# Selective-scan block with FP4 feed-forward on eight cores: one joined matmul for the two output projections, and a new order behind the scans

### What does this kernel compute?

```
h  = layernorm(x);  h1 = layernorm(h)*g + b;  h2 = h1 + (h1 @ sq_w + sq_b)
u, z = split(h2 @ in_proj);  u = silu(conv(u));  delta, B, C from u
for t: s = exp(delta*A)*s + delta*B*u;  y = (s*C).sum(n) + u*D     # 256 channels, 16 states
y  = (y * silu(z)) @ out_proj_w                                    # 256 -> 128
y  = y * (y @ srw_w + srw_b)                                       # 128 -> 128
x  = x + layernorm(h + res_scale*y)
f  = fp4_linear(silu(fp4_linear(x, w_gate)) * fp4_linear(x, w_up), w_down)   # 128 -> 352 -> 128
out = x + layernorm(f)
# fp4_linear rounds both operands in blocks of 16 to an E2M1 grid
```

### Which lines change?

The projection and its product with srw_w lie side by side in one tile, outboth, so that one matmul with 256 columns per 128 channels gives both; a bias matmul with zeros in its first half opens the bank (piece sb). The piece sr is gone. out_proj_w comes by a transfer of its own. In step numbers (32 or 40 added), the projection of tile 0 moves from 38 to 47, that is behind the last gather (46) and yg of tile 1 (45); its y3 and r from 42 to 46, and so on. The lift of the first quantization (hfM) moves from one ScalarE operation to two VectorE operations, and the two operations behind it read two tensors each.

```diff
...
     h0=(-64, -9), wT=(20,), wTe=(20,), half_w=(-135,), oT=(21,), oTe=(22,), oc=(22,), oce=(24,),
-    yg=(5, 5), ot=(6, 12), y2s=(9, 10), sr=(7, 12), y3=(10, 12), r=(10, 13), mom3=(11, 14), rs3=(6, 14), z1=(14, 16),
-    x1=(15, 14), mom4=(14, 17), rs4=(21, 20), zc=(17, 19), am=(17, 19), rc=(20, 20), sc=(21, 23), xn=(21, 20),
-    hfM=(19, 24), lift=(22, 22), low=(22, 23), hfq=(24, 24), hfqT=(22, 22), hfT=(25, 27), g=(27, 27), th=(29, 28),
+    yg=(5, 5), sb=(4, 7), ot=(15, 11), y2s=(16, 10), y3=(14, 12), r=(14, 13), mom3=(15, 14), rs3=(15, 14), z1=(18, 16),
+    x1=(19, 14), mom4=(18, 17), rs4=(21, 20), zc=(19, 19), am=(19, 19), rc=(20, 20), sc=(21, 23), xn=(21, 20),
+    hfM=(22, 22), lift=(22, 22), low=(22, 23), hfq=(24, 24), hfqT=(22, 22), hfT=(25, 27), g=(27, 27), th=(29, 28),
     gd=(29, 29), up=(28, 31), ud=(30, 29), am2=(31, 31), rc2=(34, 31), sc2=(39, 33), xn2=(34, 33), hhM=(36, 31),
...
         tapw = sb("tapw", [P, TAPS, DI])
-        mix = sb("mix", [P, DT * NX + DT * DM + DM])
+        mix = sb("mix", [P, DT * NX + DM])
         xpw = mix[:, 0:DT * NX].rearrange("p (k n) -> p k n", n=NX)
-        outw = mix[:, DT * NX:DT * (NX + DM)].rearrange("p (k n) -> p k n", n=DM)
-        srww = mix[:, DT * (NX + DM):]
+        srww = mix[:, DT * NX:]
+        outboth = sb("outboth", [P, DT, 2 * DM])
+        outw, outsr = outboth[:, :, 0:DM], outboth[:, :, DM:]
 
         dtw = sb("dtw", [BC + R1, DI])
 
-        srb = sb("srb", [1, DM + DI])
+        srb = sb("srb", [1, 2 * DM + DI])
         ones = sb("ones", [1, W])
         carryh = sb("carryh", [P, 1])
         xpwh = sb("xpwh", [P, DT, NX])
         outwT = sb("outwT", [P, DI])
-        outsr = sb("outsr", [P, DT, DM])
         negA = sb("negA", [P, DT, NS])
...
             sp.dma_start(mix[:, :], mix_d).then_inc(S["mix_in"], 16)
+            sp.dma_start(outw, outw_d.rearrange("p (k n) -> p k n", n=DM)).then_inc(S["outw_in"], 16)
             sp.dma_start(dtw[BC:, :], dtw_d).then_inc(S["small_in"], 16)
...
                     act.wait_ge(S["oc_ready"], 1)
-                    nc.scalar.activation(flat(outsr[:, :, :]), bank[bank_of["oc", 0]][:, 0:DT * DM], ACT.Copy,
-                                         scale=0.5).then_inc(S["outsr_ready"], 1)
+                    nc.scalar.activation(outsr, bank[bank_of["oc", 0]][:, 0:DT * DM].rearrange("p (k n) -> p k n", n=DM),
+                                         ACT.Copy, scale=0.5).then_inc(S["outsr_ready"], 1)
                 for j in due(h, "y2s"):
                     act.wait_ge(S["ot_ready"], j + 1)
-                    nc.scalar.activation(y2s[:, j], bank[bank_of["ot", j]][:, 0:DM], ACT.Copy,
+                    nc.scalar.activation(y2s[:, j], bank[bank_of["sb", j]][:, 0:DM], ACT.Copy,
                                          scale=0.5).then_inc(S["y2s_ready"], 1)
 
-                for j in due(h, "hfM"):
-                    act.wait_ge(quant_h[j], 4)
-                    nc.scalar.activation(hlift[:, j], hx[:, j], ACT.Abs, scale=MAGIC).then_inc(S["hfM_ready"], 1)
                 for j in due(h, "hhM"):
...
                     n = bank_of["oT", 0]
-                    pe.wait_ge(S["mix_in"], 16)
+                    pe.wait_ge(S["outw_in"], 16)
                     claim(n)
...
                     pe.wait_ge(S["oTe_ready"], 1)
+                    pe.wait_ge(S["mix_in"], 16)
                     claim(n)
                     for dt in range(DT):
                         last = nc.tensor.matmul(bank[n][:, dt * DM:(dt + 1) * DM], outwT[:, dt * P:(dt + 1) * P], srww,
                                                 start=True, stop=True)
                     last.then_inc(S["oc_ready"], 1)
                     freed[n] = (S["outsr_ready"], 1)
+                for j in due(h, "sb"):
+
+                    n = bank_of["sb", j]
+                    claim(n)
+                    nc.tensor.matmul(bank[n][:, 0:2 * DM], ones[:, 0:P], srb[:, 0:2 * DM], start=True, stop=False)
                 for j in due(h, "ot"):
 
-                    n = bank_of["ot", j]
-                    claim(n)
-                    pe.wait_ge(S["yg_ready"], j + 1)
-                    for dt in range(DT):
-                        last = nc.tensor.matmul(bank[n][:, 0:DM], yg[:, j, dt * P:(dt + 1) * P], outw[:, dt],
-                                                start=(dt == 0), stop=(dt == DT - 1))
-                    last.then_inc(S["ot_ready"], 1)
-                    freed[n] = (S["y2s_ready"], j + 1)
-                for j in due(h, "sr"):
-                    n = bank_of["sr", j]
-                    claim(n)
-                    nc.tensor.matmul(bank[n][:, 0:DM], ones[:, 0:P], srb[:, 0:DM], start=True, stop=False)
+                    n = bank_of["sb", j]
                     if j == 0:
                         pe.wait_ge(S["outsr_ready"], 1)
                     pe.wait_ge(S["yg_ready"], j + 1)
                     for dt in range(DT):
-                        last = nc.tensor.matmul(bank[n][:, 0:DM], yg[:, j, dt * P:(dt + 1) * P], outsr[:, dt], start=False,
-                                                stop=(dt == DT - 1))
-                    last.then_inc(S["sr_ready"], 1)
+                        last = nc.tensor.matmul(bank[n][:, 0:2 * DM], yg[:, j, dt * P:(dt + 1) * P], outboth[:, dt],
+                                                start=False, stop=(dt == DT - 1))
+                    last.then_inc(S["ot_ready"], 1)
                     freed[n] = (S["y3_ready"], j + 1)
...
                 for j in due(h, "y3"):
-                    dve.wait_ge(S["sr_ready"], j + 1)
+                    dve.wait_ge(S["ot_ready"], j + 1)
                     dve.wait_ge(S["y2s_ready"], j + 1)
-                    nc.vector.tensor_tensor(y3[:, j], bank[bank_of["sr", j]][:, 0:DM], y2s[:, j],
+                    nc.vector.tensor_tensor(y3[:, j], bank[bank_of["sb", j]][:, DM:2 * DM], y2s[:, j],
                                             ALU.mult).then_inc(S["y3_ready"], 1)
...
                                             ALU.mult).then_inc(quant_h[j], 1)
+                for j in due(h, "hfM"):
+                    dve.wait_ge(quant_h[j], 4)
+                    link(nc.vector.tensor_scalar(hlift[:, j], hx[:, j], MAGIC, FLOOR, ALU.mult, ALU.max))
+                    nc.vector.scalar_tensor_tensor(hlift[:, j], hx[:, j], -MAGIC, hlift[:, j], ALU.mult,
+                                                   ALU.max).then_inc(S["hfM_ready"], 1)
                 for j in due(h, "lift"):
                     dve.wait_ge(S["hfM_ready"], j + 1)
-                    nc.vector.scalar_tensor_tensor(ht[:, j], hlift[:, j], FLOOR, hx[:, j], ALU.max,
-                                                   ALU.add).then_inc(quant_h[j], 1)
+                    nc.vector.tensor_tensor(ht[:, j], hlift[:, j], hx[:, j], ALU.add).then_inc(quant_h[j], 1)
                 for j in due(h, "low"):
                     dve.wait_ge(quant_h[j], 5)
-                    nc.vector.scalar_tensor_tensor(ht[:, j], hlift[:, j], FLOOR, ht[:, j], ALU.max, ALU.subtract,
-                                                   reverse1=True).then_inc(quant_h[j], 1)
+                    nc.vector.tensor_tensor(ht[:, j], ht[:, j], hlift[:, j], ALU.subtract).then_inc(quant_h[j], 1)
                 for j in due(h, "hfq"):
...
         "taps": _np.ascontiguousarray(given("attn_conv_w").T),
-        "mix": _np.ascontiguousarray(_np.concatenate([x_proj, rows("attn_out_proj_w"), rows("attn_srw_w")], axis=1)),
+        "mix": _np.ascontiguousarray(_np.concatenate([x_proj, rows("attn_srw_w")], axis=1)),
+        "outw": _np.ascontiguousarray(rows("attn_out_proj_w")),
         "dtw": _np.concatenate([given("attn_dt_w"), given("attn_dt_b").reshape(1, -1)], axis=0),
-        "srb": _np.concatenate([given("attn_srw_b"), given("attn_conv_b")]).reshape(1, -1),
+        "srb": _np.concatenate([_np.zeros_like(given("attn_srw_b")), given("attn_srw_b"), given("attn_conv_b")]).reshape(1, -1),
         "w_gate": _np.ascontiguousarray(given("ffn_w_gate")),
...
```

More of the change, by code:

```diff
@@ L40, with program @@
         ("dp", 0): 2, ("conv0", 0): 2}
-def program(nc, x_d, head_d, taps_d, mix_d, dtw_d, srb_d, w_gate, w_up, w_down, out_d):
+def program(nc, x_d, head_d, taps_d, mix_d, outw_d, dtw_d, srb_d, w_gate, w_up, w_down, out_d):
     fp32 = mybir.dt.float32
@@ L99, in program @@
     READ_BY = dict(hnT="h1T", sq="hT", conv0="u0", conv1="u1", xp="dtB", cp="Ct", dp="dd", z="zs", w0="wTe", w1="wTe",
-                   w2="wTe", oT="oTe", oc="oce", ot="y2s", sr="y3", hfqT="hfT", g="gd", up="ud",
+                   w2="wTe", oT="oTe", oc="oce", sb="y3", hfqT="hfT", g="gd", up="ud",
                    hqT="hqTe", hqT2="hqTe", down="dm")
@@ L201, in program @@
         amax2, recip2, sc2 = sb("amax2", [P, C, HB]), sb("recip2", [P, C, HB]), sb("sc2", [P, C, HB])
-        names = ("head_in taps_in mix_in small_in w_in out_done const_ready ones_row rest_zeroed a_exp a_ready diag_ready "
```

(5 more changed lines are left out.)

### Where does the old version spend its time?

How to read it: one execution, slowest core, us unless ns; L and a number is a source line. 1 busy time by engine, 2 the same in 40 slices (tenths; PEclk the granted TensorE clock), 3 DMA queues, 4 the chain that set the end, 5 groups by cost and what they waited for, 6 DMA issues and landing times.

```text
span 107.7 us, 1323 instructions; the slowest of 8 cores (100.8 to 107.7 us)
## 1 busy us (share of the span) xinstructions
PE 76.5 (71%) x371; PEld 58.3 (54%) x371; DVE 82.3 (76%) x160; ACT 56.3 (52%) x117; POOL 53.9 (50%) x54
## 2 busy tenths in 40 slices
PE   3928999999993062177896654555697998988940
PEld 3904766675851040155684633443495895856930
DVE  1259803999597899999994999998925387879951
ACT  4010033398289992389987998989621111241110
POOL 4068170070790039999999999561003727101301
PEclk9996569967999655555559999999755556999999
DMA  2976000049800876000000000000000000000000
GB/s 45 287 167 216 0 0 0 6 148 359 272 9 15 285 251 235 0 3 0 0 0 3 0 0 0 0 0 0 6 0 0 0 0 0 0 9 0 0 24 24
DMA packets 6491, 6.36 MB, mean 59 GB/s; under 512 B 362, under 2 KB 6228, under 8 KB 6484
## 3 DMA queue, kind: packets, MB, share of 16 engines
q1 hardware_dynamic: 6340, 5.93, 17.3%
q10 hardware_dynamic: 144, 0.35, 1.2%
HBM read 6.12 MB, written 0.16 MB: 58 GB/s over the span
## 4 chain that ended last, share of the span: by engine, by line
PE 38%; DVE 32%; issue 12%; ACT 10%; DMA 4%; POOL 1%; POOLq 1%; DVEq 0%; ACTq 0%
DVE hs L761 19%; PE bank L497 11%; PE bank L572 10%; DMA xs<-in_x 4%; ACT bank L414 3%; PE bank L565 3%; DVE dB L258 3%; PE bank L662 2%; PE bank L674 2%; ACT hc L401 2%; PE bank L585 2%; PE bank L597 2%; PE bank L669 1%; PE bank L553 1%; ACT L442 1%
## 5 line engine op out<-in xcount | busy, mean ns | idle before, releaser
L258 POOL TENSOR_TENSOR dB<-du,Bbc 128x1024 f32<-128x1024 f32 (+1 forms) x19 | 36.5, 1956 | 12.6 <-DMA Bbc<-b_rows 7.0
L761 DVE TENSOR_TENSOR_SCAN hs<-bank,dB 128x512 f32<-128x512 f32 x24 | 27.2, 1205 | 1.6 <-ACT bank L414 1.4
L414 ACT ACTIVATE bank<-delta,negA 128x512 f32<-128x512 f32 (+1 forms) x40 | 24.0, 605 | 6.4 <-DVE hs L761 6.0
L497 PE MATMUL bank<-ident,hs 128*128 128x128 f32 x56 | 12.2, 347 | 12.7 <-DVE hs L761 12.7
L497 PE MATMUL bank<-ident 128*128 128x128 f32 x98 | 16.0, 328 | 1.8 <-POOL ones L306 1.8
L497 PEld LDWEIGHTS bank<-ident,hs 128*128 128x128 f32 x56 | 7.9, 174 | 16.3 <-DVE hs L761 16.3
L497 PEld LDWEIGHTS bank<-ident 128*128 128x128 f32 x98 | 14.7, 174 | 2.9 <-POOL ones L306 1.8
L401 ACT ACTIVATE hc<-bank,Ct 128x256 f32<-128x256 f32 x32 | 13.5, 462 | 2.4 <-PE bank L497 2.4
L497 PE MATMUL bank<-ident,hc 128*128 128x128 f32 x64 | 13.2, 338 | 0.0
L572 PE MATMUL bank<-hT,tapw 128*128 128x256 f32 (+3 forms) x32 | 11.4, 519 | 0.0
L497 PEld LDWEIGHTS bank<-ident,hc 128*128 128x128 f32 x64 | 10.2, 179 | 0.1
(11 more groups left out here) (139 smaller groups left out, 128.1 us busy)
## 6 DMA issues: line engine op xcount, KB each, us to landing
Bbc<-b_rows SPq DMA_DIRECT2D x8, 512.0 KB, 5.8
taps<-in_taps SPq DMA_DIRECT2D x1, 512.0 KB, 6.1
head<-in_head ACTq DMA_DIRECT2D x1, 339.5 KB, 3.7
xs<-in_x SPq DMA_DIRECT2D x2, 128.0 KB, 5.2
mix<-in_mix SPq DMA_DIRECT2D x1, 232.0 KB, 7.2
wraw<-in_w_down SPq DMA_DIRECT2D x1, 176.0 KB, 5.4
wraw<-in_w_gate SPq DMA_DIRECT2D x1, 128.0 KB, 5.8
wraw<-in_w_up SPq DMA_DIRECT2D x1, 128.0 KB, 5.5
```

The costliest lines, as they stand in the source:

```text
L258: return engine.tensor_tensor(dB[:, i % HR, :, cols], du[:, :, cols], row, ALU.mult)
L414: nc.scalar.activation(bank[DECAY[dt]][:, cols], delta[:, dt, cols], ACT.Exp, scale=negA[:, dt, state:state + 1]).then_inc(S["dA_ready"], 1)
L497: return nc.tensor.matmul(out, src, ident[0:m, 0:m], start=start, stop=stop, is_transpose=True)
L761: nc.vector.tensor_tensor_scan(states(i, dt, cols), bank[DECAY[dt]][:, cols], dB[:, i % HR, dt, cols], first, ALU.mult, ALU.add).then_inc( ...
```

### What were the times without the change?

| | |
|---|---|
| time, median of 3 runs (lowest to highest) | 108.42 us (108.33 to 110.23) |
| profiled execution: span of its slowest core, core 2 | 107.7 us |
| spans of cores 0 to 7 | 104.3, 100.8, 107.7, 106.7, 101.3, 105.1, 105.5, 103.0 us |
| busy on core 2: TensorE, VectorE, ScalarE, GpSimd | 71%, 76%, 52%, 50% |
| granted TensorE clock from 80 to 82 us, cores 0 to 7 | 1.00, 1.00, 0.50, 0.50, 1.00, 1.00, 0.62, 1.00 |

### What happened to the run time?

The edit cost 6.0% of the run time.

| | before | after |
|---|---|---|
| time, median of 4 executions (lowest to highest) | 108.5 us (108.33 to 110.23) | 115.16 us (113.65 to 115.74) |
| ratio, with its 95% interval | | 1.060 (1.047 to 1.072) |
| time of the profiled execution | | 115.3 us |
| span of its slowest core (core 2 in both) | 107.7 us | 113.5 us |
| start of the first yg, over the cores | 73.6 to 78.2, mean 76.1 | 73.2 to 80.1, mean 77.0 |

The account below looks back on a forecast made before the run. It took VectorE, shared by two tiles after the scans, as the bound: +2.5 us for y3 and +0.6 per tile for the lift, +3.7 at full clock; clock effects considered, it predicted 110.3 us, range 107.6 to 112.2.

Parts of the forecast that it names:

- the first tile's y3: After the scans: y3 now waits for the last scan, transposes, copy, bias and joined matmul, then y2s; +2.5 us.
- the earlier yg of the second tile: First projection no longer ahead of the second tile's last transposes: yg about 1 us earlier at full clock, but wasted.
- the second y3: Stands behind the first tile's maxima in VectorE's queue and moves by as much as the first y3.
- +3.7 us at full clock: Forecast's sum for the end behind the scans: later y3 plus the lift on VectorE in both tiles.
- the terms of the forecast: Last scan's end to y3: transposes 0.3, copy 0.6, gather 0.4, bias 0.4, 256 columns twice 1.0, y2s 0.4 us.
- The move of the first quantization's lift from ScalarE to VectorE: One ScalarE operation becomes two on VectorE, in a nearly full stretch: +0.6 us per tile.
- the halved clock behind the scans: Core 2 ran there at half clock, about 4 us behind core 4; losing that fall would hide the cost there.
- the later gap: Keep-warm block's end to next transpose: grows from 1.1 to some 5 us; a clock fall there costs 1 us more.
- cores 0 and 3: Ending at 104.3 and 106.7 us, they would set the end at 108 to 109 if core 2 lost its clock fall.

### Why the time rose by 6% where 1.7% was forecast

**Main cause.** The kernel became slower, 115.2 us against 108.5 (ratio 1.060, 1.047 to 1.072), because the first tile's output projection stands behind the second tile's last transposes in TensorE's queue, and so behind the last scan. That delays everything behind y3, the product of the projection with its second projection, by 3.2 us at full clock. And TensorE, left without that work while the last scans run, falls to 1.2 GHz on seven cores of eight; with a second fall further down that costs 2.6 us more. With only the old order put back, and the joined matmul, the new transfers and the VectorE lift kept, the ratio to the kernel before was 1.003 (0.997 to 1.009). With only the new order put on the kernel before, it was 1.048 (1.038 to 1.058).

**The account of the end,** from the first yg (the gating of the first tile) to the last output operation. The first three sums are from cores with the clock full throughout, the last from a core with both falls (31.12 to 31.20 us on seven cores):

| step | from | to | us |
|---|---|---|---|
| joined matmul and lift on VectorE (old order) | 24.87 | 25.31 | +0.44 |
| late order at full clock (both gaps of TensorE filled with useless transposes) | 25.31 | 28.54 | +3.23 |
| clock at 1.2 GHz in two places (the change as it is) | 28.54 | 31.17 | +2.63 |

**Right: the first tile's y3 is what matters, and the earlier yg of the second tile is worth nothing.** The forecast put the second y3 behind the first tile's maxima in VectorE's queue, so that it moves by as much as the first. From the first to the second y3 it takes 3.79 us with the late order and with the early one alike, the joined matmul in both: that delay is passed on in full. At full clock the yg of the second tile did come 0.75 us earlier (3.98 to 3.23 us behind the first yg), about the 1 us that was forecast, and nothing came of it. The Trainium skill, "TensorE: Matmul & The Clock Gate", table of specs, lists VectorE's queue as strict first in, first out. The trace agrees: on core 2 the last input of the second y3 was there at 88.91 us, and it started at 91.10, right behind the start of the first tile's maxima (90.90).

**Right in sum, in part by luck: +3.7 us at full clock.** Measured 28.54 less 24.87, +3.67 us. The terms were off and their errors cancel: the y3 was given +2.5 us and, at full clock, moved by 2.99 (5.32 less 2.33); from the last scan's end to y3 it took 3.60 us at full clock, where the terms of the forecast add to 3.1, 0.62 for the bias matmul instead of 0.4 and 1.17 instead of 1.0 up to the copy of the joined result. The move of the first quantization's lift from ScalarE to VectorE was given 1.2 us for both tiles and cost 0.91 in the old order (7.76 less 6.85). In the old order the joined matmul saved 0.24 us to the first y3 (2.33 to 2.09) and 0.21 more to the second, which the sum did not name. In the late order it costs: at full clock the first y3 came 4.7 us behind the first yg with two separate projections and 5.3 us with the joined one: in the traces ScalarE's copy no longer runs beside a second projection and the second tile's bias matmul (0.62 us) stands in front. So of the 3.2 us of the late order, 2.4 come with separate projections too (2.33 to 4.7).

**Wrong: the clock.** The forecast took the halved clock behind the scans as a matter of core 2, which the new order might even lose, and put nothing into its sum for a fall ahead of the first y3; only for the later gap it named 1 us. The new order brings the fall on nearly every core, and makes it dearer. In the old order the clock had fallen by the first y3 on four cores of eight in the kernel before, on four with the transfers alone and on two with the old order put back; in the new order it fell on seven, and on six each with the order alone and with the lift back on ScalarE (one traced execution of each kernel). In the old order the first tile's projection runs while the last scans run: in the 2.00 us from the start of the first yg TensorE was busy for 1.43 to 1.46 us. Without it there TensorE was busy for 0.80 to 0.91 us. On core 2 it waited 1.20 us for the last scan, and the clock went to 0.50 ahead of the two joined projections. The step to the first y3 took 7.25 to 7.32 us on seven cores and 5.29 on the one whose clock stayed up, where before it took 2.3 on four and up to 3.6 on the others. Ten useless transposes in that wait kept the clock at 1.00 to the first y3 on seven cores of eight and brought the joined matmuls from 3.78 to 1.99 us and the first y3 from 7.29 to 5.32: this shows that the idle stretch is the cause of the fall there. What brought the falls of the old order was not tried. The Trainium skill, "TensorE: Matmul & The Clock Gate", Part 1, names two levels, 1.2 GHz for an idle and 2.4 GHz for a busy TensorE; the windows of this trace show the same two, 0.50 and 1.00.

**About right: the later gap.** The forecast saw the gap ahead of the first tile's quantized transpose grow from 1.1 to some 5 us and named a fall of the clock in it as a possible 1 us. It came: a wait of 3.74 us ahead of the quantized transpose, and the clock at 0.50 from 96 to 98 us on core 2. It costs 0.64 us in the changed kernel (8.40 less 7.76), and more when something else gets faster: with the first gap filled and this one open, the block of 20 useless transposes ahead of the second tile's quantized transpose took 3.83 us instead of 2.35, and of the 1.97 us won at the y3 only 0.8 reached the end. With 42 more useless transposes in this gap as well, the end became another 1.8 us shorter. With the lift back on ScalarE, a step 1.2 us shorter ended as 0.3.

**Wrong: the step from one core to the time.** The forecast added its sum to the ends of single cores, and let the half clock of the slowest core hide it: cores 0 and 3 were to set the end at 108 to 109. For core 0 that is 104.3 and 3.7; for core 3, at 106.7, it leaves out 1.4 us of the 3.7, without a reason given. Since all cores have the cost of the order and nearly all that of the clock, the mean of the end rose by 5.1 us (25.9 to 31.0), 6.3 us where the clock had been full. The latest core of the profiled executions started its last output operation at 111.2 us instead of 105.3.

**Open.** The measured difference, 6.7 us between the medians, is larger than the 5.1 us of the mean end. In the trace after, the latest first yg came at 80.1 us, in the trace before at 78.2. With the transfers alone the ratio was 1.000 (0.993 to 1.007) and the latest first yg came at 80.1 us too. In the other five traces it came at 79.6 to 80.9, so the 78.2 of the trace before is the earliest of all eight. Whether the rest is more than the spread of the cores' starts was not tried.

### What carries over to other kernels?

Work that only fills a gap of one engine is not free to move: before putting it behind something, look at what it was keeping busy, and at whose queue it will now wait in. Joining two small matmuls saved under half a microsecond in the old order and cost 0.6 us to the first y3 in the new one; taking the first tile out of the shadow of the last scans cost 3.2 us with the joined matmul, and the clock lost with it 2.6 more. A gain within such a chain counts by what reaches its end: of 1.97 us won at its first product 0.8 arrived, and of 1.2 us further down 0.3, as the clock and a block of useless transposes took the rest.

### What did the runs show of the hardware that was not expected?

A wait of 1.2 us in a stretch in which TensorE was busy for 0.80 of 2.00 us stood ahead of a fall to 1.2 GHz, while further down in the same trace TensorE idled for 3.74 us and the clock was still at 0.91 in the mean of the two microseconds in which that wait ended. The clock fell at this step on seven cores and not on the eighth, where TensorE was busy for 0.90 of 2.00 us as on others; in the kernel before it fell on four cores of eight with 1.46 us busy on each of them, and stayed on others with the same. So this is to be read from the granted clock of every core, not of the slowest alone.

A keep-warm block at 1.2 GHz is itself a queue: 20 transposes took 2.35 us at the full clock and 2.9 to 3.8 us with the clock down at their start, and the useful transpose behind them waited up to 1.8 us with its data ready (core 6 of the kernel before with only the new order).
